# A narrower band in the wavelet product, and the channel product in quarter tiles

**Profiler page.** The page is one execution under the profiler, slowest core; times in us unless marked ns, Lnnn a source line. Parts: engine busy times, 40 slices in busy tenths (PEclk is TensorE's granted clock), DMA queues, the critical chain, the costliest instruction groups (busy, mean ns, idle before and its releaser), DMA issues.

```text
span 2383.8 us, 79559 instructions
## 1 busy us (share of the span) xinstructions
PE 2234.0 (94%) x29084; PEld 1916.9 (80%) x29084; DVE 1817.3 (76%) x2000; ACT 1506.7 (63%) x2532; POOL 1233.2 (52%) x916
## 2 busy tenths in 40 slices
PE   6999999999999969999999999999999998777775
PEld 6999999999999967888888888888888887324554
DVE  4777777777777748888888889888888884119775
ACT  3555555555555547777777777777777774226664
POOL 1222222222121208888888888888888886003221
PEclk9999999999999989999999999999999999888766
DMA  4666566666666667777666666666666665629998
GB/s 138 209 211 211 208 210 209 212 207 212 207 211 208 213 237 235 224 220 218 223 224 221 220 222 224 222 219 220 223 224 222 221 223 216 246 55 281 292 290 269
DMA packets 328177, 521.74 MB, mean 219 GB/s; under 512 B 19686, under 2 KB 226342, under 8 KB 309970
## 3 DMA queue, kind: packets, MB, share of 16 engines
q1 hardware_dynamic: 289250, 484.65, 62.3%
q10 hardware_dynamic: 38896, 36.67, 4.5%
HBM read 340.84 MB, written 179.99 MB: 218 GB/s over the span
## 4 chain that ended last, share of the span: by engine, by line
PE 83%; DMA 5%; SPq 4%; DVE 3%; issue 3%; ACT 1%; ACTq 1%; POOL 0%; DVEq 0%; POOLq 0%
PE banks L1099 21%; PE banks L1013 19%; PE banks L1028 14%; PE banks L1088 10%; PE banks L1069 9%; PE banks L1058 6%; DMA out<-arena 3%; SPq L495 2%; PE banks L1159 2%; PE banks L1132 1%; SPq L493 1%; DVE ust L945 1%; PE banks L1177 1%; DVE arena L952 1%; DMA low_scratch<-arena 1%
## 5 line engine op out<-in xcount | busy, mean ns | idle before, releaser
L540 POOL TENSOR_TENSOR arena<-arena 128x1024 f32<-128x1024 f32 x256 | 487.0, 1902 | 141.1 <-DVE arena L877 141.1
L1099 PE MATMUL banks<-arena 128*128 128x128 f32 x4096 | 526.5, 282 | 3.2 <-DMA arena<-x 3.2
L1099 PEld LDWEIGHTS banks<-arena 128*128 128x128 f32 x4096 | 478.4, 192 | 62.5 <-issue 50.2
L544 POOL TENSOR_TENSOR arena<-arena 128x1024 f32<-128x1024 f32 x256 | 505.0, 1973 | 20.1
L525 POOL TENSOR_TENSOR arena<-arena 128x518 f32<-128x518 f32 x128 | 165.4, 1292 | 646.6 <-DVE arena L816 646.6
L1013 PE MATMUL banks<-arena 128*64 128x134 f32 (+1 forms) x8192 | 491.3, 276 | 2.7 <-ACT arena L617 2.7
L847 DVE SCALAR_TENSOR_TENSOR banks<-arena,banks 128x512 f32<-128x512 f32 x512 | 361.1, 752 | 148.1 <-PE banks L1099 148.1
L1013 PEld LDWEIGHTS banks<-arena 128*64 128x64 f32 x8192 | 470.4, 136 | 2.9 <-issue 2.9
L816 DVE RECIPROCAL arena<-arena 128x518 f32<-128x518 f32 (+1 forms) x136 | 448.2, 3296 | 4.6
L1028 PE MATMUL banks<-arena 128*64 128x96 f32 x8192 | 363.2, 246 | 2.6 <-DVE arena L812 2.6
L693 ACT ACTIVATE arena<-arena 128x1024 f32<-128x1024 f32 x256 | 269.8, 1054 | 135.9 <-DVE arena L847 135.8
(11 more groups left out here) (86 smaller groups left out, 2009.7 us busy)
## 6 DMA issues: line engine op xcount, KB each, us to landing
arena<-x SPq DMA_DIRECT2D x256, 1024.0 KB, 5.3
out<-arena SPq DMA_DIRECT2D x128, 510.0 KB, 3.3
out<-arena SPq DMA_DIRECT2D x128, 385.5 KB, 3.4
low_scratch<-arena ACTq DMA_DIRECT2D x128, 259.0 KB, 2.6
arena<-low_scratch SPq DMA_DIRECT2D x127, 259.0 KB, 2.9
out<-arena SPq DMA_DIRECT2D x128, 129.0 KB, 7.3
arena<-w_modes SPq DMA_DIRECT2D x5, 2560.0 KB, 8.7
f_scratch<-arena SPq DMA_DIRECT2D x256, 40.0 KB
```

What stands on the lines that cost most here:

```text
L540: pool.tensor_tensor(wide, wide, spread(rstd[s][:, 8 * g:8 * g + 8, :], [(2, 8), (0, C), (1, 2)]), ALU.mult)\
L544: pool.tensor_tensor(by_channel, by_channel, spread(lnq, [(2, C), (0, 8), (0, 2)]), ALU.add).then_inc(vb_done, 1)
L1099: last = pe.matmul(psum[:, 2 * g + m // 2, at:at + 128], tile[:, 2 * g + hh, 128 * m:128 * m + 128], wmix, start=True, stop=True)
```

**Old kernel.**

| | before |
|---|---|
| median of 3 runs | 2386.51 us (2385.15 to 2387.27) |
| profiled execution | 2385.59 us |
| its span | 2383.8 us |
| TensorE busy (matmul) | 2234.0 us, 94% |
| VectorE, ScalarE, GpSimd busy | 76%, 63%, 52% |
| chain that ended last | TensorE 83%, DMA 5% |
| of the chain, by line | L1099 21%, L1013 19%, L1028 14%, L1088 10%, L1069 9%, L1058 6% |

**Reference program.**

```python
# layer 0: x is (2, 64, 512, 512)
aW, dW = dwt(x, along w)                 # one level of db4, 512 -> 259
u_LH = detail of dwt(aW, along h); u_HL = approx of dwt(dW, along h)
gm = sqrt(u_LH**2 + u_HL**2 + 1e-08)
g = 1 / (1 + gm**2 / 0.1**2)
u_k = x + resize(g * u_LH) + resize(g * u_HL)      # linear, 259 -> 512
y = einsum('bchw,oc->bohw', u_k, conv_w) + conv_b
y = relu(layernorm over the 64 channels of y)
# layer 1
x_ht = dht_2d(y)                         # 20 x 20 modes are kept
y = dht_2d(x_ht[:20, :20] mixed over channels by w1) / (512 * 512)
y = blur(y, 9 taps, four axes) * mask over w
```

**Modification.** The constant matrix of the product along w is cut from windows of 96 columns to the 67 that its band needs, and the product writes only those. In the row stage the channel product used a 128 x 128 weight tile of x and a moving matrix `wmix` of 128 columns, with the weights of the two samples interleaved and zeros between them; now each sample (64 partitions) and each half of 128 positions is a matmul of its own with 64 x 64 weights and 64 moving columns, and the two samples go to different PSUM banks. The channels in all later tiles of the row stage lie sample by sample instead of interleaved, and the access patterns of VectorE, ScalarE and GpSimd follow. `sq` becomes 32 x 64, so that the sum over channels reads neighbouring elements. Register values for waits are computed ahead of the waits.

```diff
-WIN = 96
-    dwt_w = np.zeros((128, CH, 2, WIN))
+    dwt_w = np.zeros((128, CH, 2, BAND))
-            dwt_w[:, m, f, :] = band[f, ws:ws + WIN, 128 * m:128 * m + 128].T
+            dwt_w[:, m, f, :] = band[f, 64 * m:64 * m + BAND, 128 * m:128 * m + 128].T
...
 # along_w
-                            ws = min(64 * m, LOW - WIN)
                             for e in range(2):
                                 at = MAIN * (1 - f) + 128 * t + 64 * e
-                                last = pe.matmul(psum[64 * e:64 * e + 64, 4 + 2 * f + t, ws:ws + WIN], zs[s][:, m, at:at + 64],
+                                last = pe.matmul(psum[64 * e:64 * e + 64, 4 + 2 * f + t, 64 * m:64 * m + BAND], zs[s][:, m, at:at + 64],
                                                  dwt_w[:, m, f, :], start=(m == 0), stop=(m == CH - 1), skip_group_check=True)
...
-            def products(n, tile, g):
+            def products(n, tile, g, arrived=None):
+                pe.compute_val(n - 1)
+                if arrived is not None:
+                    pe.compute_val(arrived[1])
+                pe.wait_ge(prep, 15)
+                if arrived is not None:
+                    pe.wait_ge(*arrived)
                 if on(n - 2):
                     pe.wait_ge(added, n - 1)
-                for m in range(CH):
-                    for hh in range(2):
-                        at = 256 * (m % 2) + 128 * hh
-                        last = pe.matmul(psum[:, 2 * g + m // 2, at:at + 128],
-                                         tile[:, 2 * g + hh, 128 * m:128 * m + 128], wmix, start=True, stop=True)
+                for hh in range(2):
+                    for m in range(CH):
+                        for b in range(2):
+                            for e in range(2):
+                                at = C * (CH * hh + m)
+                                w = 128 * m + 64 * e
+                                last = pe.matmul(psum[64 * e:64 * e + 64, 2 * g + b, at:at + C],
+                                                 tile[64 * b:64 * b + 64, 2 * g + hh, w:w + 64],
+                                                 wcol[64 * b:64 * b + 64, :], start=True, stop=True)
                 last.then_inc(y_done, 1)
...
 # GpSimd: scale_shift
-                wide = v.rearrange("p t (o b) -> p t o b", b=2)
-                pool.tensor_tensor(wide, wide, spread(rstd[s][:, 8 * g:8 * g + 8, :], [(2, 8), (0, C), (1, 2)]), ALU.mult)\
-                    .then_inc(vn_done, 1)
+                pool.tensor_tensor(v, v, spread(rstd[s][:, 16 * g:16 * g + 16], [(1, 16), (0, C)]), ALU.mult).then_inc(vn_done, 1)
                 pool.wait_ge(vn_done, n + 1)
-                by_channel = v.rearrange("p t (o b) -> p o t b", b=2)
-                pool.tensor_tensor(by_channel, by_channel, spread(lnq, [(2, C), (0, 8), (0, 2)]), ALU.add).then_inc(vb_done, 1)
+                by_channel = v.rearrange("p t (o e) -> p o t e", e=2)
+                pool.tensor_tensor(by_channel, by_channel, spread(lnq, [(2, C // 2), (0, 16), (1, 2)]), ALU.add).then_inc(vb_done, 1)
...
 # ScalarE: relu
-                act.activation(tt[s][g].rearrange("p m h c -> p (m h c)"), v.rearrange("p a c -> p (a c)"), ACT.Relu).then_inc(t_done, 1)
+                act.activation(tt[s][g].rearrange("p m h (b o) -> p (h b) m o", b=2), v.rearrange("p (a m) o -> p a m o", m=CH), ACT.Relu).then_inc(t_done, 1)
...
 # VectorE: reduce
-                dve.tensor_reduce(var[s], sq[s].rearrange("p t (o b) -> p t b o", b=2), axis=AX.X, op=ALU.add).then_inc(summed, 1)
+                dve.tensor_reduce(var[s], sq[s], axis=AX.X, op=ALU.add).then_inc(summed, 1)
```

More of the change, by code:

```diff
@@ L85, in constants @@
     dft_w = dft_w.transpose(1, 0, 2, 3).reshape(128, CH, KC)
-    dft_h = np.zeros((128, CH, 2, MODES, WIN))
+    dft_h = np.zeros((128, CH, 2, MODES, 96))
     for k2 in range(MODES):
@@ L170, in spread @@
             return bass.AP(tensor=ap.tensor, offset=ap.offset, ap=[ap.ap[0]] + [list(d) for d in dims])
-        wmix = carve(128)
-        lnq = carve(128)
         wcol = carve(C)
+        lnq = carve(C)
         eps = carve(1)
@@ L179, in build @@
         dwt_h = carve(CH, 2, BAND)
-        dwt_w = carve(CH, 2, WIN)
+        dwt_w = carve(CH, 2, BAND)
         dwt_rem = carve(2, RG * REM)
@@ L187, in build @@
         wt, lnw_bc, lnb_bc, cb_bc, sgn, rec_w, bias_c = (carve(C) for _ in range(7))
-        bias_row = carve(C, 2)
+        bias_row = carve(2, C)
         sums = carve(4)
@@ L207, in build @@
         pre = arena_t[:, top[0]:top[0] + (PRE - 1) * LOW].rearrange("p (a b) -> p a b", b=LOW)
-        sq = [carve(16, 128) for _ in range(2)]
+        sq = [carve(32, C) for _ in range(2)]
         ring_end = top[0]
         assert (PRE - 1) * LOW <= 2 * 16 * 128
[L211 to L214, removed]
+        var = [carve(32) for _ in range(2)]
+        std = [carve(32) for _ in range(2)]
+        rstd = [carve(32) for _ in range(2)]
+        yp = [carve(16, C) for _ in range(YPS)]
         tt = [[carve(CH, 2, 128) for _ in range(2)] for _ in range(2)]
@@ L217, in build @@
         p2_top = top[0]
-        dft_h = carve(CH, 2, MODES, WIN)
+        dft_h = carve(CH, 2, MODES, 96)
         top[0] = keep_top
@@ L356, in load_pair @@
                 v = src.rearrange("p a b -> p (a b)")
-                queue.dma_start(pair[b][64 * s:64 * s + 64, :], v[b:b + 127:2, :]).then_inc(pair_in, 16)
+                queue.dma_start(pair[b][64 * s:64 * s + 64, :], v[64 * b:64 * b + 64, :]).then_inc(pair_in, 16)
         def store_modes(queue, v, e):
@@ L407, in _ @@
             sp_.dma_start(srow[1], low_dram[:, PRE + 1:PRE + 3, :]).then_inc(srow_in[1], 16)
-            sp_.dma_start(arena_t[:, dft_h.offset:dft_h.offset + CH * 2 * MODES * WIN], k["dft_h"]).then_inc(tail_in, 16)
+            sp_.dma_start(arena_t[:, dft_h.offset:dft_h.offset + CH * 2 * MODES * 96], k["dft_h"]).then_inc(tail_in, 16)
             def load_spectrum(m):
@@ L507, in _ @@
             pool.memset(zero, 0.0).then_inc(zeroed, 1)
-            pool.memset(wmix, 0.0).then_inc(zeroed, 1)
             for s in range(2):
@@ L581, in _ @@
                 act.dma_start(dst, bass.AP(tensor=src.tensor, offset=0, ap=[[0, 128], [1, C]])).then_inc(const_in, 16)
-            act.dma_start(acol, bass.AP(tensor=ln_w.tensor, offset=0, ap=[[1, C], [0, 2], [1, 1]])).then_inc(const_in, 16)
+            act.dma_start(acol, bass.AP(tensor=ln_w.tensor, offset=0, ap=[[0, 2], [1, C], [1, 1]])).then_inc(const_in, 16)
             for dst, name in ((up_w, "up_w"), (up_h, "up_h"), (dft_w, "dft_w")):
@@ L663, in low_pair @@
                 for b in range(2):
-                    act.activation(rmix[s][0:UP, :, :, :].rearrange("p m r (o b) -> p b (m r) o", b=2)[:, b],
+                    act.activation(rmix[s][0:UP, :, :, :].rearrange("p m r (b o) -> p b (m r) o", b=2)[:, b],
                                    psum[0:UP, banks[b], :].rearrange("p (t o) -> p t o", o=C), ACT.Copy).then_inc(rmixed, 1)
@@ L673, in ring_pair @@
                     slot = (p * 2 + r) % RING
-                    act.activation(ring[:, bass.ds(slot, 1), :].rearrange("p a (m c) -> p (a m) c", c=128), both[:, :, r, :], ACT.Copy)\
-                        .then_inc(ringed, 1)
+                    act.activation(ring[:, bass.ds(slot, 1), :].rearrange("p a (b m o) -> p (a b) m o", b=2, m=CH),
+                                   both[:, :, r, :].rearrange("p m (b o) -> p b m o", b=2), ACT.Copy).then_inc(ringed, 1)
             for p in range(PRE // 2):
@@ L692, in square @@
                     act.wait_ge(summed, freed)
-                act.activation(sq[s][:, 8 * g:8 * g + 8, :], v, ACT.Square).then_inc(squared, 1)
+                act.activation(sq[s][:, 16 * g:16 * g + 16, :], v, ACT.Square).then_inc(squared, 1)
             def window(i):
@@ L784, in _ @@
             dve.wait_ge(const_in, 16 * NCONST)
-            dve.wait_ge(zeroed, 5)
+            dve.wait_ge(zeroed, 4)
             dve.tensor_scalar(sgn, lnw_bc, 0.0, 2.0, ALU.is_ge, ALU.mult).then_inc(prep, 1)
@@ L798, in _ @@
             dve.wait_ge(prep, 10)
-            lnq2 = lnq.rearrange("p (o b) -> p o b", b=2)
-            wm2 = wmix.rearrange("p (o b) -> p o b", b=2)
+            dve.tensor_tensor(lnq, lnb_bc, rec_w, ALU.mult)
             for b in range(2):
                 h = slice(64 * b, 64 * b + 64)
[L803 to L806, removed]
+                dve.scalar_tensor_tensor(bias_row[:, b, :], cb_bc, sums[:, 3:4], sgn, ALU.add, ALU.mult)
+                dve.scalar_tensor_tensor(wcol[h, :], wt[h, :], sums[h, 2:3], sgn[h, :], ALU.add, ALU.mult).then_inc(prep, 1)
             def gate(n, s, lh, hl_v, sa, sb, nu, de, re, squares, nd, done, count, reuse):
@@ L843, in _, with add_row, mixed_row @@
                 dve.wait_ge(low_out[s], 16 * NIMG // 2)
-            def add_row(dst, base, h, hh, slot, f):
+            def add_row(dst, base, h, slot, f):
                 return dve.scalar_tensor_tensor(
```

(23 more changed lines are left out.)

**Effect.** Change in run time: -6.3%.

The kernel after takes 2235.58 us (median of four runs, 2233.65 to 2237.17) against 2386.69 us before (median of four runs too): a ratio of 0.9367, with a 95% interval of 0.9351 to 0.9384. That is 151 us less.

A forecast was written before the change was run, and what follows sets the result against it. The prediction took TensorE as the limit in both stages, with GpSimd and VectorE bounding the row stage afterwards. 2386 - 95 - 90 = 2201 us with full overlap, about 2291 with none; it forecast 2225 us, range 2190 to 2300.

The forecast's parts named there:

- two cases: Row stage's product: all four quarters at work at once give 2201 us, no overlap about 2291; the former somewhat likelier.
- The 24 us set aside for a dearer product: Row stage: overlap of the four quarters held likely but not complete, so 2225 us was forecast in place of 2201.
- the two terms: Savings subtracted from 2386 us: 95 us in the image stage and 90 us in the row stage.
- The band: by columns: Image stage, product along w: time goes by columns, 12.7 ns less a record, 104 us, taken as 95.
- The quarters: Row stage's channel product: 64 records in four quarters at once cost about 1.11 us, like the mix, against 1.98.
- The step that missed: Row stage: GpSimd's 7.75 us and VectorE's 7.78 bound the unit, which settles near 8.0 us, 0.7 less.
- the row stage's term: Row stage: 0.7 us saved in each of 128 units, 90 us, if all four quarters work at once.
- Two quarters at a time: Row stage's product: if only two quarters run at once, 27 to 35 ns a record, 1.7 to 2.2 us, nothing gained.
- The way to slower: Product along w: weight loads set its 41.9 ns, band saves nothing, row-stage products cost 0.7 us more, 2570 us; slower 0.07.

**Why the prediction was right, and where it missed.**

The forecast was 2225 us with a range of 2190 to 2300, made of 95 us in the image stage and up to 90 us in the row stage; the kernel took 2235.6, and 2386.7 before the change. That the number was so near is in part luck. The forecast lay between two cases, 2201 us if the four quarters work fully at once and 2291 if they do not. The first came true in its price for the product, and yet its sum was 35 us too low. The 24 us set aside for a dearer product, which did not come, made up for most of what the two terms had too much for other reasons.

**Main cause.** TensorE was the limit in both stages, busy for 448.10 of 460 us in the one and 587.07 of 590 in the other, and the change gives it less to do in each. With the band of 67 columns alone the kernel took 2298.7 us, with the row stage's part alone 2321.1, against 2386.0 for the kernel before in the same rounds; the two gains, 87 and 65 us, add to the 151 us of the whole change.

**The band: by columns, as forecast.** The forecast took the product along w to cost time by its columns, 12.7 ns less for a record, 104 us in all, and lowered this to 95 because a shorter matmul would hide its weight load less well. A record now comes every 29.8 ns where it took 41.3, 94 us over 8192 records (11.5 x 8192). By columns alone it would be 28.8 ns; the 1.0 ns on top is 8 us, near the 9 that were taken off, but no run shows that weight loads are the reason. The image stage is 83 us shorter, so this term was 12 us too large. Of the 11 us between 94 and 83, 6 are seen in one place: TensorE waits 9.0 us before the product along h (2.7 before), 2.4 of them for loads of x; a load lands 6.5 us after its issue where it took 5.2, in the same number of buffers. The other 5 were not traced.

**The quarters: their price right, and that they overlap shown.** The forecast held it for somewhat likelier than not that four quarters make a product as cheap as the mix, 1.11 us. It takes 1.10 us, where the full-width product took 1.98. With the loops turned so that each quarter's matmuls come one after another, the same product took 3.34 us and the kernel 2664.9 us: taking turns is what makes it cheap. TensorEngine Tiling (Array Packing), a page of the Trainium skill, says under Key Properties that different tiles can load weights and multiply in parallel. The trace agrees with that, at three quarters' worth of work at a time (52.2 ns a record in series, 17.2 in turn), below the four tiles that this page of the Trainium skill counts.

**The step that missed: what bounds the unit once TensorE is faster.** The forecast put the bound of a unit of four rows at GpSimd's 7.75 us and VectorE's 7.78 us of work, and let the unit settle near 8.0 us, 0.7 us less, without a reason for the 0.2 on top. The unit settled at 8.11, 0.51 us less. About half of the difference is the start: it was 8.62 us, by the first and last record of the product of x, and not 8.71, which was reckoned from a count of records in a stretch that reaches past the last of them. The other half is the bound. GpSimd was not the reason: with its second operation, the shift, left out for half of the channels the kernel took 2236.6 us, the same. VectorE was not either, as it still waited 88.8 us for the products. The bound was a ring of waits through two queues that go in order. ScalarE copies the mix only behind a square and a relu; TensorE's stretch along w waits for the copies (118.1 us in all, 0.3 before); the next products stand behind the stretch; VectorE waits for the products, and the square for VectorE. With the copies moved ahead of the relu, nothing else, the kernel took 2186.7 us and the unit 7.74, at VectorE's own 7.72 us of work (928.07 us in 930). So the row stage's term was 25 us too large, 90 where 65 were measured; VectorE's work was rightly sized, but it becomes the bound only with that order of ScalarE's queue, which is worth 49 us more.

**Two quarters at a time.** The forecast said that nothing would be gained if only two quarters ran at once, at 1.7 to 2.2 us a product. By its own figures 1.7 us against 1.98 would have saved about 0.5 us of TensorE's time in a unit; that case did not come about.

**The way to slower.** The forecast's strongest way to slower was that weight loads and not columns set the pace of the product along w, so that the band saves nothing. It fell with the band alone, 2298.7 us.

**What to carry to other kernels.**

When the engine that is the limit gets faster, the next limit is not simply the next busiest engine: follow the new first wait back through every in-order queue it stands in, for an instruction of a third engine that was early enough before may now be late. Here the place of one such copy in ScalarE's queue was worth 49 us, found by a wait of TensorE that was 0.3 us in all before the change and 118.1 after it. Small matmuls packed into quarters of the array gained here only when issued in turn (2235.6 us in turn, 2664.9 in series), and a packing by rows alone should be tried against one by rows and columns, as the two differed here by 51 us.

**What the runs showed of the hardware.**

- Eight float32 matmuls, which are sixteen records, in each of four 64 x 64 quarters: 17.2 ns a record when the quarters take turns, 52.2 ns when they come one after another.
- Two halves of 64 rows with weights of 128 columns gained little: taking turns they gave a record every 57.2 ns, more than the 52.2 of a 64 x 64 quarter alone, while the mix of the channels, with weights of 66 columns on halves of 64 rows too, gave one every 30 to 35 ns. TensorE: Matmul & The Clock Gate, a page of the Trainium skill, says under LDWEIGHTS (loading the stationary operand) that the time of a weight load goes by its columns and not by its rows. The halves' slowness agrees with that in direction; no run here timed a load alone.
